# Fifty bf16 products with no reader, issued among the fp32 products of a node update

## The diff under test

A function `idle_products(n)` issues n bf16 products of 128 x 128 weights (the identity) by 432 columns of the first `A` buffer into PSUM bank 0, which nothing reads. Eight stand ahead of the node update, after two waits that make the bank and the operand free to use, and two behind each of the three groups of fp32 products of every chunk: 8 + 7 x 6 = 50. They are in TensorE's own order of instructions, and no engine waits for their results. `STORED` is 6.

```diff
+        def idle_products(n):
+            for _ in range(n):
+                nc.tensor.matmul(bank[0][:, 0:A_WIDE[STORED]], ident_b[:, :], A_in[0][:, 0, 0:A_WIDE[STORED]], start=True, stop=True)
+
+        pe.wait_ge(s_hid3, NT)
+        pe.wait_ge(s_Ac, NT)
+        idle_products(8)
         pe.wait_ge(s_acc, NT)
         pe.wait_ge(s_wina, len(SUPERS))
         for t in range(NC + 2):
@@
                 last.then_inc(s_sumT, 1)
+                idle_products(2)
             if 1 <= t <= NC:
@@
                 nc.tensor.matmul(bank[2 + q % 2][0:HID, 0:w], W21[:, :], hT[:, q % 2, 0:w], start=True, stop=True).then_inc(s_u, 1)
+                idle_products(2)
             if t >= 2:
@@
                 last.then_inc(s_second, 1)
+                idle_products(2)
```

## What the kernel has to compute

```python
x_p, x_f = x[src], x[dst]
flow = concat([concat([x_f, x_p, ea], 1), concat([x_p, x_f, ea], 1)], 0)
total = segment_sum(relu(flow @ Wf1 + bf1) @ Wf2 + bf2, concat([dst, src]), n)
x = layernorm(x + relu(total @ Wn1 + bn1) @ Wn2 + bn2)          # the node update
neigh = segment_sum(x[src], dst, n) / max(count(dst), 1)
x = layernorm(x + relu(concat([x, neigh], 1) @ W + b))
```

## The kernel as it stood

| what | value |
|---|---|
| time, median of 3 runs | 1230.7 us (1230.63 to 1234.41) |
| time of the profiled execution | 1230.43 us |
| its span | 1228.5 us |
| mean granted TensorE clock | 0.887 |
| TensorE matmul busy | 1027.4 us (84%) |
| VectorE busy | 886.5 us (72%) |
| ScalarE busy | 683.0 us (56%) |
| GpSimd busy | 783.1 us (64%) |

### Profiler output for the unedited kernel

The page is one execution under the profiler, slowest core; times in us unless marked ns, Lnnn a source line. Parts: engine busy times, 40 slices in busy tenths (PEclk is TensorE's granted clock), DMA queues, the critical chain, the costliest instruction groups (busy, mean ns, idle before and its releaser), DMA issues.

```text
span 1228.5 us, 44646 instructions
## 1 busy us (share of the span) xinstructions
PE 1027.4 (84%) x18475; PEld 966.7 (79%) x18475; DVE 886.5 (72%) x3233; ACT 683.0 (56%) x1259; POOL 783.1 (64%) x817
## 2 busy tenths in 40 slices
PE   4685627999978987798779679999899999988896
PEld 3573517999978987798779679999899999986555
DVE  8678877888866866675678657878888887775614
ACT  2530005777756665575566556776777777774110
POOL 2777777777777777777777777777777777100000
PEclk9655658999989988999889889999999999997596
DMA  5461103222213220331032122132121102104180
GB/s 199 155 247 25 30 18 85 58 79 67 66 36 86 62 60 19 87 81 42 16 99 73 38 53 76 50 82 56 39 46 30 40 22 45 24 10 183 66 245 16
DMA packets 129226, 86.26 MB, mean 70 GB/s; under 512 B 57108, under 2 KB 126203, under 8 KB 128632
## 3 DMA queue, kind: packets, MB, share of 16 engines
q1 hardware_dynamic: 101916, 69.51, 19.2%
q0 software_dynamic: 25792, 13.26, 4.8%
q10 hardware_dynamic: 1308, 0.55, 0.2%
HBM read 39.42 MB, written 43.82 MB: 68 GB/s over the span
## 4 chain that ended last, share of the span: by engine, by line
POOL 42%; PE 29%; issue 16%; DVE 9%; ACT 3%; ACTq 1%; DMA 1%; SPq 0%; POOLq 0%; DVEq 0%
POOL placed L556 42%; PE bank L1256 5%; PE bank L1252 5%; PE bank L1254 5%; PE bank L1351 3%; PE bank L1233 3%; PE bank L1281 3%; PE bank L1287 2%; DVE hot L960 2%; PE bank L1265 1%; DVE hid L973 1%; ACT hid L657 1%; PE bank L1335 1%; PE bank L1326 1%; PE bank L1239 1%
## 5 line engine op out<-in xcount | busy, mean ns | idle before, releaser
L556 POOL DMA_INDIRECT placed<-rows,places x797 | 770.6, 967 | 259.6 <-issue 242.4
L960 DVE TENSOR_SCALAR hot<-number,tile 128x128 bf16<-128x128 uint16 x1800 | 341.9, 270 | 30.5 <-DMA tile<-placed 30.5
L1252 PE MATMUL bank<-V,hotT 128*128 128x128 bf16 x2700 | 304.0, 223 | 0.0
L1254 PE MATMUL bank<-U,hotT 128*128 128x128 bf16 x2700 | 303.2, 222 | 0.0
L1256 PE MATMUL bank<-Cw,rowT 128*128 128x128 bf16 x2700 | 302.7, 222 | 0.0
L968 DVE SCALAR_TENSOR_TENSOR bank<-bank,hid 128x512 f32<-128x512 f32 (+2 forms) x229 | 158.6, 692 | 164.2 <-ACT hid L657 158.0
L647 ACT ACTIVATE hotT<-bank 128x1024 bf16<-128x1024 bf16 (+2 forms) x229 | 230.0, 1004 | 43.2 <-PE bank L1233 42.1
L663 ACT ACTIVATE hid<-bank 128x512 bf16<-128x512 f32 (+2 forms) x229 | 135.0, 590 | 183.8 <-DVE bank L968 179.3
L657 ACT ACTIVATE hid<-bank 128x512 bf16<-128x512 f32 (+2 forms) x229 | 136.2, 595 | 110.9 <-PE bank L1256 106.4
L1252 PEld LDWEIGHTS bank<-V,hotT 128*128 128x128 bf16 x2700 | 194.1, 100 | 0.3
L1281 PE MATMUL bank<-hid,hot 128*128 128x64 bf16 (+1 forms) x2700 | 120.8, 195 | 87.1 <-DVE hid L973 74.6
(11 more groups left out here) (210 smaller groups left out, 992.0 us busy)
## 6 DMA issues: line engine op xcount, KB each, us to landing
blocks_out<-A SPq DMA_DIRECT2D x30, 490.0 KB
A<-blocks_out SPq DMA_DIRECT2D x6, 2450.0 KB, 14.8
placed<-fill SPq DMA_DIRECT2D x9, 1600.0 KB, 10.7
tile<-placed SPq DMA_DIRECT2D x222, 64.0 KB
placed<-rows,places POOLq DMA_INDIRECT x797
ea_in<-in_edge_attr_dram SPq DMA_DIRECT2D x19, 184.0 KB
ea_in<-in_edge_attr_dram SPq DMA_DIRECT2D x11, 176.0 KB
ea_in<-in_edge_attr_dram SPq DMA_DIRECT2D x3, 192.0 KB
```

The costliest lines, as they stand in the source:

```text
L556: pool.indirect_dma_start(out=placed, in_=rows[:, m % RR, c, :], in_offset=None, out_offset=bass.IndirectOffsetOnAxis(ap=index, axis=0)).t ...
L960: ins = v.tensor_scalar(hot[:, k % RH, side, c, :], number[:, at:at + P], who, None, ALU.is_equal)
L1252: nc.tensor.matmul(to, hotT[:, k % 2, c * P:(c + 1) * P], V[:, j, t, :], start=c == 0 and t == 0, stop=False)
L1254: nc.tensor.matmul(to, hotT[:, k % 2, (n + c) * P:(n + c + 1) * P], U[:, i, t, :], start=False, stop=False)
```

## Measured

The edit hardly moved the run time (-0.22%).

The changed kernel takes 1228.28 us (median of 13 runs, 1227.46 to 1230.49) beside 1230.70 us for the kernel before (13 runs). The ratio is 0.9978, with a 95% interval of 0.997 to 0.9985: faster by 0.2%, or 2.4 us. The profiled execution has the same span as the one shown of before, 1228.5 us, but in it the edge loop ended 2.6 us later. So both traces are read from a mark: the start of the last sums of the edge loop (`L1281 PE x3`).

What follows compares the result with a forecast made beforehand. TensorE at half clock was taken to bound the node update. About 4 us less the delay up to the first layer norm, some 2 us from the last chunks and up to 2 on `A` gave 4 to 7 us saved: 1225.5 us, range 1220 to 1240.

Steps and rivals of the forecast that it cites:

- the clock bounds the node update at 0.50: Node update: TensorE sets the pace at half its clock; a chunk costs 4.66 us of TensorE, back to back.
- The price of a product: Added products of 432 columns: 0.19 us each at full clock, 0.38 at half, from the 150 products on `A`.
- the first eight take about 3 us and delay the first transposes by about 1 us: Ahead of the node update, while TensorE mostly waits for VectorE: eight products take about 3 us, delaying transposes about 1 us.
- the eight raise the clock near 1125 us and the pairs hold it: Node update: clock back near 1125 us and held by later pairs, so a chunk costs 3.5 us instead of 4.66.
- The forecast for a chunk, 3.5 us: fp32 chunk of the node update with its six added products at full clock: 2.33 + 6 x 0.19 us, instead of 4.66.
- about 4 us less the delay: Saving over the four chunks up to the first layer norm at full clock, less the delay from the first eight.
- 2 us more come from the last chunks, and up to 2 us from the products on `A` at full clock: Behind the first layer norm: some 2 us from the last chunks, up to 2 us as products on `A` start at full clock.
- The other side, pairs too sparse to hold the clock: Node update: each chunk carries 2.3 us more, about 10 us in all, giving 1241 us; slower by over 0.3% had chance 0.25.

## Afterwards

### Why the prediction was right or wrong

**The main cause, shown.** The added bf16 products brought TensorE back to full clock for about 20 us of the node update, and a chunk of fp32 products then took 3.45 us instead of 4.66, the added ones included. From the last sums of the edge loop to the third chunk's addition into `y` that saved 3.59 us. Then TensorE paused for 0.97 and 1.30 us under the first layer norm and just behind it, the clock fell near 1148.6 us, and the last chunks, with the added pairs at half clock among them, took 1.43 us more than before. The products on `A` took 0.46 us less. The sum is 2.64 us between the two traces, and 2.4 us between the medians. With the pauses filled by 22 more such products the clock stayed at 1.00 through the whole node update in the traced execution, and the kernel took 1223.61 us (ratio 0.9949, 0.9931 to 0.9967). With only the 12 products behind the layer norm left out it took 1226.49 us (0.9969, 0.9958 to 0.998); in its trace the stretch from the third chunk's addition to the products on `A` was 1.95 us shorter. Whether the pauses as such or the lack of bf16 products in them let the clock fall was not told apart.

**That the clock bounds the node update at 0.50: right.** The fp32 product of 512 columns with `W21` (two records in the trace) took 1.90 us at 0.50 and 1.00 us at 1.00, the four with `Wn2b` (eight records) 1.85 and 0.81 us. The Trainium skill, "TensorE: Matmul & The Clock Gate", Part 1, says that the slow clock is the default and that activity releases it. The traces agree in so far as eight bf16 products of 2.88 us are followed by 1.00. They differ in the kernel before, where fp32 products filled TensorE from 1126.23 to 1142.33 us and the clock stayed at 0.50. There the measurement decides.

**The price of a product, 0.19 us at full clock and 0.38 at half: right.** An added pair took 0.36 to 0.37 us in most places at 1.00, and the eight took 2.88 us at 0.50, which is 0.36 each.

**That the first eight take about 3 us and delay the first transposes by about 1 us: the time right, the delay larger but partly hidden.** The eight took 2.88 us. The first transposes began 3.75 us behind the last sums of the edge loop instead of 1.61, so 2.14 us later. But the first addition into `hT`, which in the kernel before waited for other work of VectorE, came only 0.73 us later (4.61 us behind the same sums instead of 3.88), and that is what the chunks lost.

**That the eight raise the clock near 1125 us and the pairs hold it: it came so, but the pairs earn nothing.** The clock rose near 1128.1 us, in an execution whose edge loop ended 2.6 us later, and stayed. The forecast for a chunk, 3.5 us, was met, and so was that for the stretch, about 4 us less the delay: from TensorE's first product with `W21` to the third chunk's addition into `y` passed 11.64 us instead of 16.10, so 4.46 less, of which 3.59 are left after the later start. (Four times 1.16 us is 4.6, which the forecast rounded down.) But with only the eight added, and no pairs, the kernel took 1227.92 us (0.9984, 0.9974 to 0.9994), as fast within the intervals. There the third chunk's addition came 17.57 us behind the edge loop's last sums, beside 17.44 with the pairs: the clock fell earlier, near 1135.3 us, but no chunk carried 1.1 us of products of no use. With only the pairs added, and not the eight, it took 1229.16 us (0.9997, 0.9978 to 1.0016), no measurable gain.

**That 2 us more come from the last chunks, and up to 2 us from the products on `A` at full clock: wrong.** This is the step that failed. The forecast had said that the clock may fall under the layer norm, and then counted these savings as if it did not. In fact the last chunks lost 1.43 us, since at half clock the pairs cost twice as much and three of the six there lay on the chain (0.83, 0.72 and 0.72 us); and the products on `A` started at 0.50 again and gained 0.46 us, which may be chance: the clock rose 3.4 us after their start instead of 4.3, and in kernels without the late pairs it rose about 3 to 5.5 us after it. Filling the pauses with 22 more products brought both: against the changed kernel the products on `A` began 4.15 us sooner behind the edge loop (1 us of it from the start of the node update, the rest behind the third chunk's addition) and took 27.05 us instead of 28.48. The forecast of 1225.5 us was therefore about 3 us too low, and its likeliest verdict, faster by over 0.3%, did not come; the range of 1220 to 1240 us held the time, as it would have held no change at all.

**The other side, pairs too sparse to hold the clock: not so in the changed kernel.** All its 13 runs lie between 1227.46 and 1230.49 us. With the pairs but without the eight, one run in ten took 1238.38 us, near the 1241 us that this path forecast, and its mean clock of 0.889 lies below the 0.897 to 0.903 of the other nine. That fits a node update at half clock; where it was slow was not seen.

### What to carry to other kernels

Where a stage of fp32 products stands at half clock with TensorE already full, a burst of bf16 products of no use ahead of it can pay, if its own time hides under a wait. What comes after decides the gain: look for the next pause of TensorE and fill that, since products that fit into a wait cost nothing there, and leave them out where the clock has fallen and TensorE is on the chain. Measure the parts alone: here 8 of the 50 products brought as much as all of them within the intervals, and 12 cost 1.95 us of the stretch in which they stood.

### What was not expected of the hardware

- With only the eight products added, the granted clock stayed at 1.00 for some ten microseconds of fp32 products (from the window at 1125 us to the fall near 1135.3), although such products did not raise it from 0.50 in 16 us of the kernel before. It does not always stay so long: with the eight, and VectorE's fill of `nei_win` moved to a later place, it fell near 1127.9 us, after a pause of 1.45 us and 2.3 us of fp32 products.
- Pauses of 0.97 and 1.30 us with two added pairs between them were followed by a fall in the changed kernel, and one of 1.65 us was with only the eight added. Pauses of 1.28, 0.37, 0.32 and 0.78 us at the end of the edge loop, in the kernel with the later pauses filled, were not, so the length of a pause alone did not decide.
- The clock at which the eight products run differs between executions: in the timeline they take 3.08 us at 0.50 in the changed kernel, but 1.62 us at 1.00 in the kernel with the eight and the moved fill, where the clock had not yet fallen. With the 12 late products left out it had not fallen either, and the third chunk's addition came 16.47 us behind the last sums of the edge loop instead of 17.44, so the difference is worth about 1 us here. The Trainium skill, "TensorE: Matmul & The Clock Gate", Part 1, says that the window in which activity is watched runs freely and does not start anew with a kernel. The traces agree in so far as the fall does not keep a fixed distance from the end of the edge loop: it came 0.8 us behind the last sums in the changed kernel, 5.9 us behind them with only the pairs added, and only behind the first layer norm with the late products left out.
